# A macaron block on eight cores: a new order of all steps, and more expert outputs summed on GpSimd

## The diff under test

The list of steps is new throughout (419 steps for 405). Of the 32 expert jobs, 13 instead of 22 are summed by VectorE out of PSUM, 11 instead of 8 are scaled on ScalarE, 8 instead of 2 on VectorE; folds and joins on GpSimd are 19 each instead of 10 each. Normalisations of a unit on ScalarE are 4 instead of 6. The splitting of the gate weights and the small vectors stand ahead of the first normalisation. Of the matmuls without a result, 2 are gone. S has 4 places instead of 3, and `fold` one place for every folded pair. The code can now also run "wide" jobs (one expert over two units), but no pair is listed as wide; job j now means half, pair and unit within the half.

```diff
-S_RING = 3
+S_RING = 4
 H_RING = 16
 FILLER = 3.0e38
-BUSY = {"ident": 5, "x": 0, "stats": 1, "moments": 3, "rstd": 1, "turn": 3}
-SCALED = (((), (1,), (0, 1), (0, 1)), ((0,), (0, 1), (0,), (1,)))
-NORM_ON_ACT = [('L', 1), ('L', 2), ('L', 3), ('1', 0), ('1', 1), ('1', 2)]
+BUSY = {"ident": 5, "x": 0, "stats": 1, "moments": 2, "rstd": 1, "turn": 2}
+WIDE_PAIRS = (((), ()), ((), ()))
+NORM_ON_ACT = [('0', 2), ('0', 3), ('1', 1), ('L', 3)]
...
-stat0.0 mom0.0 rstd0.0 zero.0 norm0.0 w1hi.0 w1lo.0 yT0.0 hi0.0 lo0.0 w1hi.1 gatew.0 stat0.1 score0.0 w1lo.1 b2hi.0
-up.0 mom0.1 sc0.0 rstd0.1 w1hi.2 best0.0 up.1 w1hi.3 w1lo.2 relu.0 w1lo.3 up.2 comb0.0 relu.1 norm0.1 cs0.0 up.3
-b2lo.0 relu.2 stat0.2 zero.1 yT0.1 cT0.0 stat0.3 down.0 hi0.1 mom0.2 cC0.0 lo0.1 relu.3 rstd0.2 vectors.0 bias0.0 up.5
-mom0.3 xb0.0 wrh.0 rstd0.3 sum.0 down.3 relu.5 score0.1 norm0.2 rsum.0 sc0.1 down.1 sum.3 yT0.2 up.4 best0.1 hi0.2
-sum.1 down.5 comb0.1 down.2 cs0.1 waD.5 lo0.2 cT0.1 fold.5 up.7 sum.2 cC0.1 relu.4 score0.2 join.5 relu.7 up.8 sc0.2
...
-cT1.3 down.25 cC1.3 relu.30 fold.29 down.28 sum.25 join.29 bias1.3 up.31 xb1.3 store.2 down.30 sum.28 relu.31 sum.30
-down.31 sum.31 store.3
+stat0.0 mom0.0 vectors.0 gatew.0 zero.0 rstd0.0 norm0.0 w1hi.0 w1lo.0 yT0.0 hi0.0 lo0.0 score0.0 stat0.1 up.0 w1hi.1
+w1lo.1 up.2 mom0.1 rstd0.1 sc0.0 best0.0 b2hi.0 w1hi.3 w1lo.3 up.6 w1hi.2 relu.0 comb0.0 cs0.0 cT0.0 cC0.0 norm0.1
+yT0.1 hi0.1 down.0 w1lo.2 b2lo.0 bias0.0 up.4 stat0.2 stat0.3 lo0.1 relu.6 down.6 relu.2 up.1 xb0.0 mom0.3 sum.0
+mom0.2 sum.6 neg0.2 relu.4 down.4 sum.4 down.2 sum.2 zero.1 rstd0.3 rstd0.2 sh0.2 x1b.0 up.3 norm0.2 relu.1 score0.1
+sc0.1 neg0.3 sh0.3 up.7 yT0.2 statL.0 best0.1 momL.0 rstdL.0 comb0.1 cs0.1 relu.3 down.3 down.1 relu.7 hi0.2 wrh.0
+lo0.2 score0.2 wa.3 fold.3 join.3 normL.0 y2T.0 y2.0 norm0.3 waD.1 fold.1 join.1 sc0.2 diff.0 mix_v.0 mix_r.0 up.5
+relu.5 down.7 cT0.1 cC0.1 up.12 relu.12 bias0.1 best0.2 mix_k.0 kv.0 down.5 xb0.1 comb0.2 cs0.2 tanh.0 dec.0 sum.7
+sum.5 statL.1 ev.0 momL.1 rstdL.1 up.10 relu.10 down.12 wa.12 fold.12 join.12 up.14 relu.14 down.10 wa.10 fold.10
...
+rstd1.3 waD.24 down.30 bias1.0 waD.28 join.19 fold.24 join.24 norm1.3 yT1.3 down.22 waD.30 join.17 fold.28 fold.30
+join.30 hi1.3 lo1.3 up.29 relu.29 up.27 relu.27 xb1.0 sum.22 score1.3 down.29 sc1.3 cT1.1 best1.3 cC1.1 comb1.3 cs1.3
+waD.29 down.27 waD.27 cT1.3 cC1.3 cs1.2 join.28 fold.29 fold.27 join.29 join.27 up.25 bias1.1 xb1.1 down.23 sum.23
+cT1.2 cC1.2 store.0 store.1 relu.25 down.26 bias1.2 xb1.2 sum.26 up.31 relu.31 store.2 bias1.3 xb1.3 down.25 down.31
+sum.25 sum.31 store.3
...
+    def is_wide(j):
+        f, half, p, _ = place(j)
+        return p in WIDE_PAIRS[f][half]
...
+    def blocks_of(j):
+        return [(t, e) for e in experts_of(j) for u in units_of(j) for t in range(u * TILES, (u + 1) * TILES)]
     def scaled(j):
-        f, u, p = split(j)
-        return p in SCALED[f][u]
+        return ("wa", j) in order or ("waD", j) in order
...
-        fold = sb("fold", [P, S_RING, UNIT])
+        fold = sb("fold", [P, max(1, len(f_uses)), UNIT])
...
-                nc.gpsimd.tensor_tensor(fold[:, n % S_RING], S[:, n % S_RING, 0:UNIT], S[:, n % S_RING, UNIT:2 * UNIT],
+                nc.gpsimd.tensor_tensor(fold[:, f_uses.index(j)], S[:, n % S_RING, 0:UNIT], S[:, n % S_RING, UNIT:2 * UNIT],
                                         ALU.add).then_inc(fold_made, 1)
-            def join_pair(j):
-                f, u, p = split(j)
-                n = joined(f, u).index(j)
-                pool.wait_ge(fold_made, nth("fold", j))
-                if n:
-                    pool.wait_ge(join_made, nth("join", joined(f, u)[n - 1]))
-                elif f == 0:
-                    pool.wait_ge(x_in[u], 16)
+            def join_outputs(j):
+                f = ffn(j)
+                if is_wide(j):
+                    pool.wait_ge(*weighed(j))
                 else:
-                    pool.wait_ge(x2_made, nth("x2", u))
-                onto = XA[f] if n else (X0, X2)[f]
-                nc.gpsimd.tensor_tensor(flat(XA[f][:, here(u)]), flat(onto[:, here(u)]), fold[:, s_slot(j)], ALU.add).then_inc(join_made, 1)
+                    pool.wait_ge(fold_made, nth("fold", j))
+                for n, u in enumerate(units_of(j)):
+                    _, last = joins_before(j, u)
+                    if last:
+                        pool.wait_ge(join_made, last)
+                    elif f == 0:
+                        pool.wait_ge(x_in[u], 16)
+                    else:
+                        pool.wait_ge(x2_made, nth("x2", u))
+                    onto = XA[f] if last else (X0, X2)[f]
+                    new = S[:, s_slot(j), n * UNIT:(n + 1) * UNIT] if is_wide(j) else fold[:, f_uses.index(j)]
+                    nc.gpsimd.tensor_tensor(flat(XA[f][:, here(u)]), flat(onto[:, here(u)]), new, ALU.add).then_inc(join_made, 1)
...
-                steps = [(k, c) for k in range(PAIR) for c in range(TILES)] if j == LAST else [(k, c) for c in range(TILES) for k in range(PAIR)]
-                for k, c in steps:
-                    if j == LAST and (k, c) == (1, 0):
+                for b, (_, e) in enumerate(blocks_of(j)):
+                    if j == LAST and b == TILES:
                         pe.wait_ge(relu_made, nth("relu", j))
                         pe.wait_ge(rr_made, UNITS)
-                    at = k * UNIT + c * P
-                    last = nc.tensor.matmul(out_bank(j, k)[:, at:at + P], h_slot(j)[:, at:at + P], w2_f[:, PAIR * p + k],
+                    last = nc.tensor.matmul(out_bank(j, b // TILES)[:, b * P:(b + 1) * P], h_slot(j)[:, b * P:(b + 1) * P], w2_f[:, e],
                                             start=True, stop=True)
-                    if j == LAST and (k, c) == (0, TILES - 1):
```

More of the change, by code:

```diff
@@ L40 @@
-up.0 mom0.1 sc0.0 rstd0.1 w1hi.2 best0.0 up.1 w1hi.3 w1lo.2 relu.0 w1lo.3 up.2 comb0.0 relu.1 norm0.1 cs0.0 up.3
-b2lo.0 relu.2 stat0.2 zero.1 yT0.1 cT0.0 stat0.3 down.0 hi0.1 mom0.2 cC0.0 lo0.1 relu.3 rstd0.2 vectors.0 bias0.0 up.5
-mom0.3 xb0.0 wrh.0 rstd0.3 sum.0 down.3 relu.5 score0.1 norm0.2 rsum.0 sc0.1 down.1 sum.3 yT0.2 up.4 best0.1 hi0.2
-sum.1 down.5 comb0.1 down.2 cs0.1 waD.5 lo0.2 cT0.1 fold.5 up.7 sum.2 cC0.1 relu.4 score0.2 join.5 relu.7 up.8 sc0.2
-x1b.0 statL.0 bias0.1 up.6 relu.8 momL.0 best0.2 xb0.1 rstdL.0 down.4 norm0.3 relu.6 comb0.2 normL.0 up.9 sum.4 y2T.0
@@ L45 @@
[L45 to L59, removed]
@@ L60 @@
-wa.24 up.27 cs1.2 norm1.3 sum.23 cT1.2 fold.24 down.26 relu.27 join.24 cC1.2 yT1.3 bias1.2 store.1 down.27 hi1.3 xb1.2
-relu.25 lo1.3 sum.26 up.29 score1.3 relu.29 up.28 sc1.3 best1.3 down.29 relu.28 comb1.3 sum.27 cs1.3 up.30 waD.29
-cT1.3 down.25 cC1.3 relu.30 fold.29 down.28 sum.25 join.29 bias1.3 up.31 xb1.3 store.2 down.30 sum.28 relu.31 sum.30
-down.31 sum.31 store.3
+stat0.0 mom0.0 vectors.0 gatew.0 zero.0 rstd0.0 norm0.0 w1hi.0 w1lo.0 yT0.0 hi0.0 lo0.0 score0.0 stat0.1 up.0 w1hi.1
+w1lo.1 up.2 mom0.1 rstd0.1 sc0.0 best0.0 b2hi.0 w1hi.3 w1lo.3 up.6 w1hi.2 relu.0 comb0.0 cs0.0 cT0.0 cC0.0 norm0.1
@@ new lines @@
+sum.5 statL.1 ev.0 momL.1 rstdL.1 up.10 relu.10 down.12 wa.12 fold.12 join.12 up.14 relu.14 down.10 wa.10 fold.10
+join.10 scanB.0 scanA.0 normL.1 rcp0.0 up.8 yT0.3 hi0.3 lo0.3 down.14 wa.14 fold.14 join.14 x1b.1 rsum.0 rsumC.0 cT0.2
+cC0.2 y2T.1 y2.1 relu.8 r.0 up.9 relu.9 up.11 bias0.2 relu.11 down.8 rcp1.0 rr.0 wkvrP.0 diff.1 mix_k.1 mix_v.1 kv.1
+xb0.2 mix_r.1 dec.1 o.0 score0.3 up.13 relu.13 sum.8 statL.2 x1b.2 x2.0 momL.2 rstdL.2 sc0.3 stat1.0 best0.3 mom1.0
+rstd1.0 comb0.3 cs0.3 ev.1 scanB.1 norm1.0 normL.2 scanA.1 down.11 wa.11 fold.11 down.9 wa.9 fold.9 join.9 join.11
@@ new lines @@
+up.15 yT1.0 hi1.0 lo1.0 tanh.1 down.13 wa.13 fold.13 join.13 up.22 y2T.2 y2.2 cT0.3 cC0.3 relu.15 r.1 up.20 relu.22
+relu.20 bias0.3 down.15 rcp0.1 rcp1.1 diff.2 rr.1 wkvrP.1 mix_k.2 mix_v.2 kv.2 dec.2 xb0.3 mix_r.2 o.1 sum.15 up.16
+relu.16 score1.0 up.18 down.20 x2.1 stat1.1 mom1.1 rstd1.1 statL.3 neg1.1 sh1.1 norm1.1 tanh.2 down.16 yT1.1 hi1.1
+ev.2 momL.3 rstdL.3 scanA.2 negL.3 shL.3 sc1.0 best1.0 normL.3 scanB.2 r.2 comb1.0 cs1.0 lo1.1 up.21 y2T.3 relu.18
+y2.3 diffP.3 up.19 score1.1 up.17 rcp1.2 rcp0.2 rr.2 wkvrP.2 mix_k.3 mix_v.3 kv.3 mix_r.3 o.2 waD.16 sc1.1 wa.20
@@ new lines @@
+fold.20 down.18 relu.21 relu.17 down.21 dec.3 tanh.3 relu.19 x2.2 best1.1 stat1.2 mom1.2 fold.16 waD.18 comb1.1 wa.21
+x1b.3 rstd1.2 cs1.1 fold.18 join.16 fold.21 ev.3 up.23 down.17 norm1.2 yT1.2 relu.23 hi1.2 join.18 wa.17 fold.17
+join.21 join.20 scanA.3 scanB.3 down.19 lo1.2 r.3 up.24 relu.24 score1.2 up.28 relu.28 wa.19 fold.19 down.24 rcp0.3
+rcp1.3 rr.3 wkvr.3 o.3 sc1.2 up.30 cT1.0 cC1.0 relu.30 down.28 up.26 relu.26 x2.3 best1.2 stat1.3 comb1.2 mom1.3
+rstd1.3 waD.24 down.30 bias1.0 waD.28 join.19 fold.24 join.24 norm1.3 yT1.3 down.22 waD.30 join.17 fold.28 fold.30
@@ L78, in macaron_kernel @@
     UNITS = T // UNIT
+    HALVES = UNITS // 2
     TT = T // P
```

(147 more changed lines are left out.)

## What the kernel has to compute

```python
def ffn(x):                                    # 8 experts, top 2
    scores = x @ gate_w + gate_b
    topk_s, topk_i = jax.lax.top_k(scores, 2)
    comb = jnp.zeros_like(scores).at[rows, topk_i].add(topk_s)
    h = relu(einsum('nd,edh->neh', x, w1) + b1)
    eo = einsum('neh,ehd->ned', h, w2) + b2
    return einsum('ne,ned->nd', comb, eo)

def attn(x):                                   # x_sh is x shifted by one token
    key, value = (x * tm + x_sh * (1 - tm) for tm in (tmk, tmv))
    receptance = sigmoid(x * tmr + x_sh * (1 - tmr))
    k, v, r = key @ Wk.T, value @ Wv.T, receptance @ Wr.T
    # scan over tokens: q = max(u + k_t, w); e1 = exp(-w - q); e2 = exp(u + k_t - q)
    # a = e1 * a + e2 * v_t; b = e1 * b + e2; wkv_t = a / b
    return (wkv * r) @ Wo.T + bo

x = x + 0.5 * ffn(layernorm(x))                # x: 8 x 1024 x 128
x = x + attn(layernorm(x))
x = x + 0.5 * ffn(layernorm(x))
```

## The kernel as it stood

| what | before |
|---|---|
| median of 3 runs | 84.78 us (84.63 to 84.86) |
| span of the profiled execution, slowest core | 82.8 us |
| TensorE matmul busy | 75.8 us (92%), 588 instructions |
| VectorE busy | 70.9 us (86%), 292 instructions |
| ScalarE busy | 54.6 us (66%) |
| GpSimd busy | 38.6 us (47%) |
| one fold or one join on GpSimd (128x256) | 0.73 us |
| one scaling of a bank by VectorE (`waD`, 128x512) | 0.69 us |

### Its profile

One profiled execution on the slowest core, in us unless ns is written; L12 is line 12 of the kernel. 1 busy time (PEld: TensorE's weight loads), 2 busy tenths in 40 slices (PEclk: granted clock), 3 DMA queues, 4 the chain that ended last, 5 costly groups with the idle time before them and its releaser, 6 DMA issues.

```text
span 82.8 us, 1975 instructions; the slowest of 8 cores (82.2 to 82.8 us)
## 1 busy us (share of the span) xinstructions
PE 75.8 (92%) x588; PEld 72.2 (87%) x588; DVE 70.9 (86%) x292; ACT 54.6 (66%) x155; POOL 38.6 (47%) x94
## 2 busy tenths in 40 slices
PE   2997999999999999999599988999999999999950
PEld 2996999989999999999489876998999999999840
DVE  0344999899999899998999999999999966886990
ACT  6025597115957999949995889599996647564400
POOL 6160448007802547647875469460589057025100
PEclk9999999999999999999999999999999999999998
DMA  0979700000000000000000000000000100200102
GB/s 18 188 151 317 265 11 0 4 8 0 0 0 0 0 4 8 4 0 0 4 0 0 0 0 8 0 0 0 8 0 0 63 0 0 67 0 0 63 0 63
DMA packets 2233, 2.60 MB, mean 31 GB/s; under 512 B 256, under 2 KB 1840, under 8 KB 2224
## 3 DMA queue, kind: packets, MB, share of 16 engines
q1 hardware_dynamic: 1728, 2.16, 8.5%
q10 hardware_dynamic: 496, 0.33, 2.2%
HBM read 1.96 MB, written 0.52 MB: 30 GB/s over the span
## 4 chain that ended last, share of the span: by engine, by line
PE 75%; DVE 15%; ACT 3%; issue 3%; POOL 1%; DVEq 0%; POOLq 0%
PE O L943 29%; PE Z L911 8%; PE Z L915 8%; PE Z L912 8%; PE O L852 6%; PE TR L875 3%; DVE X L744 2%; DVE OUT L744 2%; PE TR L974 2%; PE AT L967 2%; PE SM L890 2%; PE AT L960 2%; PE AT L962 2%; DVE rcp L805 1%; PE SM L889 1%
## 5 line engine op out<-in xcount | busy, mean ns | idle before, releaser
L943 PE MATMUL O<-w_f,H 128*128 128x128 f32 x252 | 33.3, 278 | 0.5 <-ACT H L568 0.4
L943 PEld LDWEIGHTS O<-w_f,H 128*128 128x128 f32 x252 | 30.5, 191 | 1.6 <-issue 0.5
L568 ACT ACTIVATE H<-Z,pack 128x256 f32<-128x256 f32 x64 | 26.3, 477 | 6.2 <-PE Z L915 5.9
L911 PE MATMUL Z<-y_hi,w_hi 128*128 128x256 f32 x64 | 19.9, 311 | 0.0
L915 PE MATMUL Z<-y_lo,w_hi 128*128 128x256 f32 x64 | 18.1, 283 | 0.0
L912 PE MATMUL Z<-y_hi,w_lo 128*128 128x256 f32 x64 | 18.0, 281 | 0.0
L912 PEld LDWEIGHTS Z<-y_hi,w_lo 128*128 128x128 f32 x64 | 12.2, 190 | 0.0
L911 PEld LDWEIGHTS Z<-y_hi,w_hi 128*128 128x128 f32 x64 | 12.1, 189 | 0.0
L915 PEld LDWEIGHTS Z<-y_lo,w_hi 128*128 128x128 f32 x64 | 12.0, 188 | 0.0
L530 ACT ACTIVATE S<-O,comb 128x128 f32<-128x128 f32 x32 | 9.2, 380 | 3.3 <-PE O L943 2.9
L744 DVE SCALAR_TENSOR_TENSOR X<-O,comb,X 128x128 f32<-128x128 f32 x36 | 10.2, 343 | 0.7 <-PE O L943 0.4
(11 more groups left out here) (102 smaller groups left out, 139.3 us busy)
## 6 DMA issues: line engine op xcount, KB each, us to landing
w_f<-w SPq DMA_DIRECT2D x1, 512.0 KB, 7.5
X<-x SPq DMA_DIRECT2D x3, 128.0 KB, 7.2
out<-OUT SPq DMA_DIRECT2D x3, 128.0 KB, 1.9
w_f<-w SPq DMA_DIRECT2D x2, 128.0 KB, 3.8
w_f<-w SPq DMA_DIRECT2D x1, 256.0 KB, 6.0
att_T<-att_w SPq DMA_DIRECT2D x1, 256.0 KB, 7.4
X<-x ACTq DMA_DIRECT2D x1, 128.0 KB, 4.5
pack<-packed ACTq DMA_DIRECT2D x1, 78.5 KB, 2.8
```

Source lines behind the costliest of these rows:

```text
L568: last = nc.scalar.activation(h_slot(j)[:, toks(k)], z_bank(j)[:, toks(k)], ACT.Relu, bias=b1_col[:, e:e + 1])
L911: nc.tensor.matmul(z, w1_hi[:, e], y_hi[f][:, toks(u)], start=True, stop=False)
L943: last = nc.tensor.matmul(out_bank(j, k)[:, at:at + P], h_slot(j)[:, at:at + P], w2_f[:, PAIR * p + k], start=True, stop=True)
```

## Forecast, written ahead of the run

TensorE was taken to set the pace for most of the kernel, with VectorE holding it back between 40 and 58 us. Gains of 1.6 + 0.4 + 0.4 = 2.4 us gave 82.4 us, range 80.6 to 84.7 us (8 in 10).

## On the chip

New time over old: 1.0207, so slower.

The changed kernel takes 86.42 us (median of 4 runs, 86.29 to 86.86) where the kernel before takes 84.82 us in the same comparison: ratio 1.0207, 95% interval 1.0177 to 1.0237. That is slower by 1.6 us, and 4.0 us away from the forecast of 82.4 us.

A forecast was written before the change was run, and what follows sets the result against it.

The forecast's parts named there:

- VectorE's work: Whole kernel: nine sums fewer free 9.9 us, six scalings and two normalisations return 5.3 us; about 4.6 us less work.
- GpSimd's 18 further additions: GpSimd: 18 more additions of 0.73 us, 13 us on top of 38.6, with room on average.
- the crowded stretch behind VectorE: Between 40 and 58 us: TensorE loses about 3.9 us behind busy VectorE, of which 1.6 us is won.
- the start: Kernel start: one matmul without a result fewer, about 0.2 us; gate weights split earlier, about 0.2 us more.
- the end: Kernel end: only two jobs left to sum, one able to overlap the last matmuls; about 0.4 us won.
- The forecast's own counter-case: Late in the list: GpSimd's joins hold the last two units back 4 us, 86.3 us; slower by over 0.3% given 0.20.

## Review

### Why the prediction was wrong

**The main cause.** The change slows the kernel from 84.8 to 86.4 us because VectorE's normalisations, token differences and one product wait, inside their own instructions, for GpSimd's additions of 0.73 us, of which the change has 38 instead of 20. With these additions cut to two columns and everything else left, the changed kernel took 83.2 us, 3.2 us less; the same cut in the kernel before brought 0.3 us. With the additions left whole and only VectorE's normalisations in a form that doesn't wait for them, the changed kernel took 84.66 us, 1.8 us less, and with the three differences also reading one operand from PSUM 83.97 us, 2.4 us less in all. The same form of the normalisations in the kernel before measured no difference (84.6 us).

**What is wrong in the forecast: VectorE's work.** The forecast took GpSimd's 18 further additions as free, as GpSimd was busy for only 47% of the span, and had VectorE's load fall by 4.6 us: nine weighted sums fewer, six scalings and two normalisations more. VectorE's busy time rose by 1.7 us instead (72.6 us for 70.9). With the additions cut to two columns it was 69.1 us: 3.5 us of the miss come from the additions, and the other 2.8 us were missed in the sum itself. By the groups of instructions, the sums fell by 10.1 us and the scalings grew by 4.0 us, about as reckoned. The normalisations went from 3.6 to 7.0 us where 1.2 us more were expected, the differences from 0.4 to 2.3 us and the product from nothing to 0.9 us where none were expected. Of these 10.2 us, 3.8 us are waiting for GpSimd (they are 6.4 us when the additions are short), and 1.2 us are plain work that the forecast had missed in the list: two differences and one product moved from GpSimd to VectorE. The rest is overlap: where instructions of two groups of VectorE overlap, both groups count the time, which was 9.8 us before and 8.2 us after, so 1.6 us less of VectorE's work ran behind other work of its own. The busy share of GpSimd had been read as room; the price of an addition is paid by its neighbour.

**Which instructions wait.** The trace sorts them: normalisations (tensor with two per-partition scalars, SBUF to SBUF) went from 342 to 569 ns on average ahead of attention, differences (two SBUF operands) from 426 to 778 ns; scalings and sums that read PSUM, scans, reciprocals and statistics stayed as they were. Over all eight cores, the 32 normalisation instructions that began within a running fold or join took 741 ns on average, the 56 that met neither 340 ns; reciprocals, which also go from SBUF to SBUF, took 921 ns within one (42 of them) and 919 ns clear of them. Other additions hold VectorE too: a negation of the mean (128x2) took 0.54 us instead of 0.15 us beside a GpSimd addition that is neither fold nor join, with short folds and joins as well. And the kernel before had one such wait, of 0.26 us, where a negation ran into a fold. This agrees with the Trainium skill, "SBUF — State Buffer", section "Who interferes with whom": GpSimd shares a pair of SBUF ports with VectorE, and a VectorE instruction in a two-port mode, which a plain `tensor_scalar` can enter, and a GpSimd instruction shut each other out of that pair, whichever comes first, for its whole length. By the same section of the Trainium skill, a VectorE instruction with two SBUF operands also contends with a GpSimd instruction that reads SBUF, as its second operand comes through the shared read port. The pair of normalisations that began 0.07 us after a fold took 1.56 us instead of 0.60 and ended with the join behind it. The same section of the Trainium skill exempts the form of `tensor_scalar` that also writes its accumulator; here that form took 0.40 us during a fold and brought 1.8 us.

**Right in size, but not kept: the crowded stretch behind VectorE.** 1.6 us were to come back between 40 and 58 us, where TensorE started few matmuls and VectorE was busy throughout. TensorE started 129 matmuls there instead of 118, 11 × 0.12 us = 1.3 us. But between 20 and 40 us, where it had kept its pace of 167, it fell to 153, a loss of 1.7 us that the forecast had no term for, and from 58 to 78.6 us it started 166 for 175, another 1.1 us. With the additions short it started 138 between 40 and 58 us and 160 between 20 and 40 us: over both stretches 298, for 285 in the kernel before and 288 in the kernel before with the same cut. That is 1.2 to 1.6 us won, near what the forecast had, so the relief was there and the waits for GpSimd ate it. The 7 matmuls that are missing between 20 and 40 us even then (160 for 167) are not the doing of long additions.

**Right way, too small: the start.** 0.4 us were forecast for one matmul without a result fewer ahead of the transposes and the gate weights split early. The time from the first normalisation to the first gate matmul fell by 1.0 us in the median of the eight cores (2.96 to 1.92 us), by 0.44 us only in the core that the profile shows (2.97 to 2.53 us). The forecast also read the trace's twenty matmuls without a result as twenty instructions; the trace lists each of them twice, so they were ten.

**Wrong: the end.** 0.4 us were forecast as won. VectorE again works off a queue of sums up to its last instruction, the last twelve of them between 78.56 and 82.28 us; its last sum ended 1.38 us after TensorE's last matmul, where it had been 0.90 us, so 0.5 us were lost there, and just as much with the additions short.

**The forecast's own counter-case.** It had the last two units held back by a row of joins on GpSimd, by 4 us, and gave 86.3 us (82.4 + 4 is 86.4). It named the right engine, and its time is nearly the measured one, but that is luck: the last join ended at 78.69 us and the bias of the last unit was added at 79.60, with VectorE busy up to then. Joins didn't hold the end; folds and joins held VectorE's own instructions from 20 us on.

**What stays open.** Of the 3.2 us that short additions bring, 2.4 are accounted for by VectorE's waits in normalisations and differences. The other 0.8 us can be the one product with two SBUF operands (771 ns for 424), what the accumulating form costs VectorE itself (a pair takes 0.73 us for 0.60, and there are eight pairs), and the places where results of GpSimd come late in its queue; no run separates these. That the queue can matter is shown: with the normalisations of two units back on ScalarE and two differences back on GpSimd, the changed kernel took 89.93 us, and VectorE stood idle for 2.56 us waiting for one of them, as GpSimd got to it only behind a fold, a join, another addition and a product; the two edits weren't run apart, and ScalarE's normalisations have a part in it.
